# Cross-attention layers: two of four query blocks multiplied later, and the context rounded between two evictions

**Profile.** One profiled execution on the slowest core, in us unless ns is written; L12 is line 12 of the kernel. 1 busy time (PEld: TensorE's weight loads), 2 busy tenths in 40 slices (PEclk: granted clock), 3 DMA queues, 4 the chain that ended last, 5 costly groups with the idle time before them and its releaser, 6 DMA issues.

```text
span 220.8 us, 4207 instructions; the slowest of 8 cores (219.9 to 220.8 us)
## 1 busy us (share of the span) xinstructions
PE 207.9 (94%) x1621; PEld 169.2 (77%) x1621; DVE 126.3 (57%) x329; ACT 117.4 (53%) x264; POOL 30.8 (14%) x46
## 2 busy tenths in 40 slices
PE   6999899999999999999999999899999799999891
PEld 5997788879978968899987687577777557858491
DVE  0159986668669748413027829897871503165563
ACT  2167766787649955505444921077688233054643
POOL 3006910020000420085000006600000000000000
PEclk9999999999999999999999999999999999999996
DMA  4993899940000000012443442993000000000000
GB/s 81 300 239 41 342 345 323 296 174 0 3 0 0 0 0 3 0 46 39 70 73 67 69 70 52 301 312 129 3 0 3 4 0 0 4 0 0 0 3 19
DMA packets 9238, 18.82 MB, mean 85 GB/s; under 512 B 1946, under 2 KB 6530, under 8 KB 8706
## 3 DMA queue, kind: packets, MB, share of 16 engines
q1 hardware_dynamic: 9218, 18.55, 30.5%
HBM read 16.22 MB, written 0.10 MB: 74 GB/s over the span
## 4 chain that ended last, share of the span: by engine, by line
PE 73%; DVE 16%; ACT 6%; issue 2%; DMA 1%; DVEq 0%; ACTq 0%
PE ps L539 11%; PE ps L514 7%; PE ps L523 7%; PE ps L445 6%; DVE negmin L1469 5%; PE ps L792 5%; PE ps L862 4%; PE ps L806 4%; DVE wide L1336 3%; PE ps L879 2%; PE ps L758 2%; PE ps L943 2%; PE ps L475 2%; PE ps L922 2%; PE ps L623 2%
## 5 line engine op out<-in xcount | busy, mean ns | idle before, releaser
L539 PE MATMUL ps<-pt,split 128*128 128x384 f32 (+5 forms) x144 | 35.8, 362 | 0.8 <-DVE pt L1357 0.8
L1080 ACT ACTIVATE pt<-ps 128x384 fp32r<-128x384 f32 (+5 forms) x48 | 23.6, 501 | 19.5 <-PE ps L523 19.5
L1357 DVE TENSOR_TENSOR pt<-ps,pt 128x384 fp32r<-128x384 f32 (+5 forms) x48 | 27.1, 569 | 11.7 <-ACT pt L1080 11.4
L514 PE MATMUL ps<-split,qr 128*128 128x512 f32 (+3 forms) x117 | 31.5, 398 | 0.2 <-DVE negmin L1336 0.2
L1188 ACT ACTIVATE wide<-ps 128x400 f32<-128x400 f32 (+1 forms) x48 | 20.9, 504 | 15.0 <-PE ps L792 15.0
L1336 DVE CUSTOM_DVE_ANT_0 wide<-ps,bias 128x512 f32<-128x512 f32 (+3 forms) x39 | 24.7, 654 | 5.3 <-PE ps L514 5.2
L539 PEld LDWEIGHTS ps<-pt,split 128*128 128x128 f32 (+1 forms) x144 | 23.9, 189 | 4.6 <-DVE pt L1357 2.4
L523 PE MATMUL ps<-ident,wide 128*128 128x128 f32 (+1 forms) x156 | 25.0, 273 | 0.6 <-ACT wide L1073 0.6
L1469 DVE TENSOR_REDUCE negmin<-ps 128x1 f32<-128x512 f32 (+1 forms) x39 | 23.1, 649 | 3.8 <-PE ps L758 3.2
L523 PEld LDWEIGHTS ps<-ident,wide 128*128 128x128 f32 (+1 forms) x156 | 19.3, 137 | 5.2 <-issue 1.4
L514 PEld LDWEIGHTS ps<-split,qr 128*128 128x128 f32 (+1 forms) x117 | 19.8, 185 | 3.1 <-issue 0.6
(11 more groups left out here) (234 smaller groups left out, 326.7 us busy)
## 6 DMA issues: line engine op xcount, KB each, us to landing
early<-in_gu SPq DMA_DIRECT2D x4, 688.0 KB, 8.6
early<-in_w SPq DMA_DIRECT2D x2, 1024.0 KB, 13.2
wqkv<-in_qkv SPq DMA_DIRECT2D x2, 768.0 KB, 15.8
split<-bias SPq DMA_DIRECT2D x32, 45.1 KB
early<-in_down SPq DMA_DIRECT2D x2, 640.0 KB, 11.2
early<-in_wq SPq DMA_DIRECT2D x1, 1024.0 KB, 7.7
early<-in_wo SPq DMA_DIRECT2D x1, 1024.0 KB, 10.7
wgate<-in_wgate SPq DMA_DIRECT2D x2, 512.0 KB, 11.5
```

The costliest lines, as they stand in the source:

```text
L514: last = pe.matmul(dst, w[:, col:col + m], v[:, k0:k1], start=i == 0, stop=i == 2)
L539: last = pe.matmul(ps[:, 6, 0:w], lh[0:kr, c, :], rh[0:kr, tt % RING, 0:w], start=c == 0 and i == 0, stop=c == CHUNKS - 1 and i == 2)
L1080: act.activation(pthi[0:kr, tt % RING, 0:w], ps[0:kr, 3 + tt % RING, 0:w], ACT.Copy).then_inc(a["pt_hi"], 1)
L1357: dve.tensor_tensor(ptlo[0:kr, tt % RING, 0:w], ps[0:kr, 3 + tt % RING, 0:w], pthi[0:kr, tt % RING, 0:w].bitcast(FP32), ALU.subtract).then ...
```

**Starting point.**

| what | before |
|---|---|
| median of three runs | 223.65 us (222.69 to 225.88) |
| the profiled execution | 222.55 us, span 220.8 us on its slowest core |
| spans of the eight cores | 219.9 to 220.8 us |
| TensorE busy | 207.9 us, 94% of the span |
| VectorE busy | 126.3 us, 57% |
| ScalarE busy | 117.4 us, 53% |
| granted TensorE clock, mean of a core | 0.991 to 0.998 of full speed |

**Task.**

```python
qn = layernorm(x, ln_q_g, ln_q_b)               # 100 x 256
q = qn @ Wq * scale                             # 100 x 1024
k, v = jnp.split(media @ Wkv, 2, axis=-1)       # media: 1444 x 128
sim = jnp.einsum('bhid,bhjd->bhij', q, k)
sim = jnp.where(media_mask[:, None, None, :], sim, neg_inf)
out = jnp.einsum('bhij,bhjd->bhid', jax.nn.softmax(sim, axis=-1), v)
x = x + jnp.tanh(attn_gate) * (out @ Wo)
```

**Change tried.** On TensorE, blocks three and four of the product with the key weights come after the twelve score pieces of the first group. On ScalarE, the first third of the context is rounded between the two evictions of q, and the high parts of blocks three and four are written after the first group's four exponentials instead of ahead of them. VectorE's program stays as it was.

```diff
             pe.wait_ge(load["wk0"], 16)
-            for xq in range(QP):
+            def q_keys(xq):
                 if xq % 2 == 0:
                     pe.wait_ge(ev["q0"], xq // 2 + 1)
                     pe.wait_ge(q0_odd, xq // 2 + 1)
...
                 last.then_inc(A0["q_mm"], 1)
+            q_keys(0)
+            q_keys(1)
...
             for u in range(len(UNITS0[0])):
                 for j in range(NP):
                     s0_piece(0, u, j)
+            q_keys(2)
+            q_keys(3)
...
             act.wait_ge(consts, 3)
-            for half in range(2):
+            def q0_even(half):
                 act.wait_ge(mm["q0"], half + 1)
...
             def t0_hi(j):
                 k0, k1 = PIECES[j]
+                act.wait_ge(load["ctxT"], 16)
                 act.activation(thi[:, k0:k1], rawT[:, k0:k1], ACT.Copy).then_inc(a["t_hi"], 1)
...
-            act.wait_ge(load["ctxT"], 16)
+            q0_even(0)
             t0_hi(0)
+            q0_even(1)
             q0_hi(0)
             t0_hi(1)
             t0_hi(2)
...
-            for xq in range(1, QP):
-                q0_hi(xq)
+            q0_hi(1)
...
             for u in range(len(UNITS0[0])):
                 p0_exp(0, u)
+            q0_hi(2)
+            q0_hi(3)
```

**After the run.** Change in run time: +0.72%.

The kernel with the change takes 224.21 us (median of 20 runs) against 222.77 us for the kernel before, timed beside it. The ratio is 1.0072 with a 95% interval of 1.0058 to 1.0086: about 1.6 us slower by the ratio (0.0072 x 222.77) and 1.4 us by the medians, small but clear of the noise. Runs in which a die or a core shows a lower TensorE clock and a much longer span (one of the 20 here, 248.91 us) are left out of all ratios and means.

The account below looks back on a forecast made before the run. The prediction took TensorE to carry this stretch, VectorE almost level. The first transpose's -0.1 us and VectorE's +0.3 us summed to +0.2 us; it forecast 223.7 us, range 222.6 to 224.8 us.

Parts of the forecast that it names:

- a sum of +0.2 us: Whole kernel: -0.1 us at the first transpose plus 0.3 us for VectorE running later.
- the sign: Whole kernel: slightly slower, +0.2 us; within 2% had chance 0.98.
- The first score piece comes about 0.4 us earlier.: Front: the context's rounding can start only about 0.4 us earlier, and with it the first score piece and VectorE's negations.
- The 1.45 us of blocks: TensorE: two of four query blocks, half of 2.90 us, leave the front and return behind the twelve score pieces.
- such a wait, 0.7 us: Front: TensorE waits about 0.7 us ahead of the first score piece for the low parts.
- The blocks fill 0.84 us of idle time, and the first transpose gains 0.1 us.: TensorE behind the pieces: late blocks fill 0.84 us idle; first transpose at about 26.9 instead of 27.01 us.
- VectorE runs about 0.4 us later; that costs once, 0.2 to 0.4 us.: Before the first value product: low parts and subtraction about 0.4 us later, costing once, 0.2 to 0.4 us.

**Why the prediction was right in sign and too small in size.**

The forecast was 223.7 us, from a sum of +0.2 us. The measured 224.21 us lies in its range of 222.6 to 224.8 us, and the sign is right, but against the kernel before, timed beside it at 222.77 us, the loss is 1.6 us by the ratio. That the time came out within 0.5 us is luck in part. The forecast stood on the kernel before at 223.65 us, the median of three runs, and twenty runs put it 0.9 us lower, which hid most of the missing loss. The same sum and the same width of range on 222.77 us would have given about 223.0 us, with 224.1 us as the upper end, just under what was measured. (On 223.65 us the sum of +0.2 gives 223.85, not 223.7 us.)

**The main cause.** The two query blocks, put behind the first group's twelve score pieces, stand ahead of three more score pieces for which VectorE is ready. VectorE had no gap there before; after, it waits 1.22 us, then brings the low parts of blocks three and four (1.05 us) and only then the first subtraction of a transposed tile. The first value product comes 17.17 instead of 16.02 us after the context's rounding starts on seven of eight cores. With only the place of the blocks and of their high parts changed, ScalarE's rounding in its old place, the kernel took 224.14 us (ratio 1.0063); with only the rounding changed and the blocks in front it took 222.96 us (1.0015). So the place of the blocks is the cause: 1.14 us on the mean core.

**"The first score piece comes about 0.4 us earlier."** As a gain this hardly exists. Before, the rounding waited for the context on one core of eight and for the second eviction of q on seven; after, it waits for the context on all eight. Its mean start moved from 13.36 to 13.19 us only. The 1.45 us of blocks that left TensorE's front became mostly a wait ahead of the first score piece, 0.62 to 1.57 us by core: the chain of rounding, high part and low part sets the start of the pieces, not TensorE's work on the blocks. The first piece starts 2.00 to 2.02 us after the rounding before and 2.06 to 2.14 us after it with the change, though half of the blocks are gone. In the kernel before the four blocks filled that time on seven of eight cores. The prediction saw such a wait, 0.7 us, and yet took the space behind the pieces to be about as free as the one given up.

**"The blocks fill 0.84 us of idle time, and the first transpose gains 0.1 us."** Of the 0.84 us, the 0.59 us ahead of the first transpose was filled; the other 0.25 us ahead of the third unit stayed as it was (0.26 us), because the blocks come behind it. The first transpose came 13.82 instead of 13.19 us after the rounding starts, 0.63 us later. As a mean of the eight cores and in absolute time it came 0.57 us later, where 0.1 us earlier was forecast: this term missed by the most, 0.67 us. Part of it is a slip in the working. An earlier start of 0.4 us, 1.45 us of blocks and 0.84 us of filled idle time give 0.4 - 1.45 + 0.84, so 0.2 us later and not 0.1 us earlier. The other part is mostly the gain in front that did not come. Against the rounding's start the forecast's own terms give 1.45 - 0.84 = 0.61 us, close to the measured 0.63 us, by two errors that cancel: the blocks hold TensorE for 1.21 us from start to start, not 1.45, and fill 0.59 us, not 0.84. The blocks started at 24.94 us on the slowest core, 10.5 us after the rounding, because twelve pieces (4.20 and 4.16 us, with 0.26 us of waiting for VectorE to empty a bank) come first, and behind the blocks three more pieces take 2.1 us until 28.25 us: TensorE is packed from 20.94 us up to the wait ahead of the first value product.

**"VectorE runs about 0.4 us later; that costs once, 0.2 to 0.4 us."** This term was mis-sized too. As a mean of the eight cores the subtraction came 1.08 us later, not 0.4, and cost 0.51 us (the first value product 1.08 us later, the first transpose 0.57 us), not 0.3 us. Together the two terms are 1.08 us where +0.2 us was forecast. Counted from the rounding's start, VectorE's first subtraction of a transposed tile comes 16.35 us after it instead of 15.19 us on the slowest cores: 1.16 us later. It costs TensorE once, as said, but 0.48 us behind a first transpose that is already 0.63 us late. The changed kernel with VectorE's low part of block four taken later, 0.56 us less work ahead of the subtraction, took 223.24 us (1.0023) and showed no such wait; with the blocks three score pieces later still, VectorE's 1.22 us disappeared and it took 223.42 us (1.0038).

**Program order.** The Trainium skill, "PSUM — Partial Sum Buffer", section "Engine vs sequencer instructions", says that ScalarE's and VectorE's queues are strictly first in, first out, and that matmuls start and end in program order. The trace agrees for the matmuls: the fourth exponential was over at 27.59 us on the slowest core, yet the first transpose started at 28.25 us, behind the blocks and the three pieces that were placed ahead of it.

**What stays open.** The account above explains the mean core's loss of 1.14 us; the slowest core lost more, 1.74 us in the mean of the spans (220.93 to 222.67). In the changed kernel the slowest core is 1.39 us above the mean core, against 0.79 us before. The rounding's wait for the context is not shown to be the reason: three variants of the change that kept the rounding between the evictions show 0.83, 1.08 and 0.71 us, and the variant with the old order 0.85 us. All eight core spans of 223.0 us and more in the 19 runs of the changed kernel that the ratio uses have a granted clock of 0.983 to 0.990, where its other cores reach 0.999, so the clock may have a part; in the kernel before, cores at 0.990 are no slower than the others. The changed kernel was not timed beside its variants, and no run tells where its wider spread comes from.

**What to carry to other kernels.**

Moving work off the front of one engine pays only if that work set the start of what follows. Here the pieces waited for a chain through ScalarE and VectorE, and the moved matmuls had been filling that wait at no cost. Before placing a filler, look at every engine that consumes the next items, and whether it has a gap there: VectorE had none, and 1.2 us of filler on TensorE became 1.2 us of idle time on VectorE. And where a transfer's landing differs by a microsecond between cores, compare stretches from a common event on each core, not absolute times of the one slowest core.

**What the runs showed that was not expected.**

The landing of the context, issued at 2.6 us on the profiled cores, differs much by core and execution: in the changed kernel's eight cores the rounding that waits for it starts between 12.28 and 14.42 us, with the same transfers in the same order. The core on which it landed first gained nothing by it that lasted: ScalarE then waited 0.95 us for the transfers of identity and mask, and the first value product came 17.99 us after the rounding in place of 17.17. From the first value product on, all sixteen cores of the two profiled executions take 190.7 to 191.0 us, and so do the cores of the four other kernels: whatever is lost or won ahead of that point reaches the end of the kernel unchanged.
